# VectorE's wide operations in halves, x turned three blocks ahead, and a new order of GpSimd's sums: a scaled linear layer and a tanh recurrence in one kernel

## Chip, core and metric

The kernel runs on one core of one Trainium2 chip. Its time is the device time of one execution in microseconds, and the figure compared is the median of several executions. TensorE multiplies, VectorE (DVE), ScalarE (ACT) and GpSimd (POOL) work elementwise, and SyncE (SP) issues most DMAs.

## What is computed

x is (32, 512, 512): batch, time, features. Layer 0 is a linear layer that is scaled per sample; layer 1 is a recurrence over time, and both have a residual:

```python
ys = y * scale                                          # y: cond_1024
d = rsqrt(einsum('bi,io->bo', ys * ys, weight * weight) + EPS)
x = x + einsum('bsi,io->bso', x * ys[:, None, :], weight) * d[:, None, :]
xw = einsum('ntd,dh->nth', x, Wx) + b
h_next = tanh(xw_t + h_prev @ Wh)                       # 512 steps in time
x = x + hs
```

All in float32. The kernel gets its precision from products of float16 pairs (high and low parts): each product is three matmuls, hi times lo, hi times hi and lo times hi.

## The kernel before

**Tiles.** Features lie on the 128 partitions in FC = 4 chunks; batch (B = 32) and time lie in the free dimension. A block is STEPS = 16 time steps, thus 512 columns a chunk; there are NBLK = 32 blocks. A group is four steps, and a block has NG = 4 groups. `x_rows` and `x_t` hold two blocks each, by the block's parity.

**Pipeline.** Iteration i of `run_blocks` runs the 16 steps of the recurrence for block i (`rec`), the products of both layers for block i+1 (`prod`), the turning and scaling of x for block i+2 (`turn`), and the absolute maximum (`x_abs`, `bound`) for block i+3 (`bounded`). Iterations -2 and -1 are the setup. Iteration 30 has no `turn`, iteration 31 no `prod`.

**One step on TensorE** (its own `step`, then a unit of products). 16 cross products (L1011) of `wh_lo` with the high part of h; 16 products (L1030) of `wh_hi` with both parts of h, which wait for `h_lo_ready`; then a unit of six matmuls of 512 columns (L923 to L925), layer 0 in steps 0 to 7 and layer 1 in steps 8 to 15. After the recurrent products of step s come `pre_high` and `pre_cross` on VectorE (L629, L637), two tanh pairs on ScalarE (L757 gives the high part in float16, L758 the float32 value in PSUM) and `h_low` on VectorE (L646). TensorE takes these in step s+1.

**What else each engine does in a step** stands in tables from step to item, all at the top of the program. Each engine executes in program order.
- VectorE: "early" work stands between `pre_cross` and `h_low`, "late" work behind `h_low`. Early are `turn_out` (transpose of y, L613), `scale_out` (layer 0's product times zd_factor into `zd`, L589), `turn_in` (transpose of x into `x_t`, L580), all with 512 columns. `sum_out` (L596, 256 columns) is late. The eight small operations of `bound` are early or late.
- ScalarE, behind the tanhs of step s: `x1_high` (L745, high part of layer 1's input), `x_scale` (L738, in place in `x_t`), `x_abs_sum` (L727, with a read of the accumulator), `xs_high` (L717), `xw_out` (L751). In this order, each if its table names the step.
- GpSimd has no steps; it has one list per iteration: `scale_in` (L303) waits for `x_scale` of the group, `x1_sum` (L317) for `zd` of the chunk, `x1_low` (L322) for `x1_high`, `xs_low` (L309) for `xs_high`. Its order before: scale_in 0, x1_sum 0, scale_in 1, x1_low 0, x1_sum 1, scale_in 2, x1_low 1, x1_sum 2, x1_low 2, x1_sum 3, xs_low 0, x1_low 3, scale_in 3, xs_low 1 to 3.
- SP: `store(i-1, 1)`, `store(i, 0)`, `load(i+4)` in iteration i; the load waits until block i+2 is turned, since it takes the same rows.

`x1_high` waits for `x1_ready`, which GpSimd's `x1_sum` raises. `zd` has two buffers: `scale_out(n, m)` waits for `x1_sum(n, m-2)`.

Of the kernel before, what the change touches and what calls it, by code (L numbers as in the profile page):

```python
# [54 lines left out]
def cond_resid_kernel(nc, x, cond, w0, wx, wh, bias, out):  # L55
# [15 lines left out]
    with ExitStack() as ctx:  # L71
# [129 lines left out]

        TURN_LAST_AT = 5
# [24 lines left out]
        def _(sp):  # L227
# [8 lines left out]
            def load(n):  # L236

                if n >= 2:
                    sp.wait_ge(x_turned, (n - 1) * NG)
                    sp.wait_ge(x_abs_done, (n - 1) * NG)  # L240
                for q in range(NQ):
                    sp.dma_start(x_rows[quarter(q), n % 2].rearrange("p t c f -> p t (c f)"),
                                 x_blocks[n, q]).then_inc(x_loaded[n % 2], 16)

            def store(i, pair):

                sp.wait_ge(y_rows_ready, i * NG + 2 * pair + 2)
# [33 lines left out]
            for i in range(NBLK):  # L281
                block_body(i, i < NBLK - STAGES)
            sp.wait_ge(y_rows_ready, (NBLK - 1) * NG + 3)
            for q in range(NQ):
# [12 lines left out]
        def _(pool):  # L297
# [14 lines left out]
            def x1_sum(n, m, par):  # L312

                if m == 0:
                    pool.wait_ge(x_scaled, n * NG + NG)
                pool.wait_ge(zd_ready, n * FC + m + 1)
                g.tensor_tensor(x1[:, par, m, :], zd[:, m % 2, :], x_t[:, par, m].rearrange("p t b -> p (t b)"),  # L317
                                ALU.add).then_inc(x1_ready, 1)
# [11 lines left out]
            def block_body(i, rec, prod, turn, bound, par):  # L330
# [40 lines left out]
                if prod:  # L371
                    x1_low(i + 1, 1, 1 - par)
                    x1_sum(i + 1, 2, 1 - par)
                    x1_low(i + 1, 2, 1 - par)
                    x1_sum(i + 1, 3, 1 - par)
                if turn:
                    xs_low(i + 2, 0)
                if prod:
                    x1_low(i + 1, 3, 1 - par)
                if turn:  # L380
                    scale_in(i + 2, 3, par)
                    for grp in range(1, NG):
                        xs_low(i + 2, grp)
# [7 lines left out]
        def _(dve):  # L391
# [131 lines left out]
            def first_block():  # L523
# [18 lines left out]

                scale_out(0, 0)
                scale_out(0, 1)
                turn_in(1, 0, 1)
                bound(1, 0)
                scale_out(0, 2)
                bound(1, 1)
                bound(1, 2)
                wx_low(0)  # L550
                scale_out(0, 3)
# [4 lines left out]
                x1_low(1)  # L556
                turn_in(1, 1, 1)
                wx_low(2)
                x1_low(2)
                wx_low(3)  # L560
                x1_low(3)
                turn_in(1, 2, 1)
                turn_in(1, 3, 1)
                for k in range(FC):
                    wh_low(k)
                    bound(2, k)
                for k in range(FC, BOUND_OPS):
                    bound(2, k)
                link(v.tensor_tensor(first_down[:], wh_down, cond_down, ALU.mult))

            def turn_in(n, grp, par):

                if i_is(n, 0):
                    if grp == 0:
                        dve.wait_ge(x_first_half, NQ * 16)
# [4 lines left out]
                v.transpose(x_t[:, par, :, grp * GROUP:(grp + 1) * GROUP, :].rearrange("p c t b -> p t c b"),  # L580
                            x_rows[:, n % 2, grp * GROUP:(grp + 1) * GROUP]).then_inc(x_turned, 1)

            def scale_out(n, m):

                dve.wait_ge(z_done, n * FC + m + 1)

                if not (i_is(n, 0) and m < 2):
                    dve.wait_ge(x1_ready, n * FC + m - 1)
                v.tensor_tensor(zd[:, m % 2, :].rearrange("p (t b) -> p t b", t=STEPS),  # L589
                                mm_ps[m][:].rearrange("p (t b) -> p t b", t=STEPS), over_time(zd_factor[:, m, :], STEPS),  # L590
                                ALU.mult).then_inc(zd_ready, 1)
# [14 lines left out]

            def turn_out(i, grp):

                dve.wait_ge(y_ready, (i * NG + grp + 1) * 2)

                if grp % 2 == 0 and not i_is(i, 0):
                    dve.wait_ge(stored[grp // 2], i * (NQ * 16))
                v.transpose(y_rows[:, grp * GROUP:(grp + 1) * GROUP], y_t[:, grp % 2].rearrange("p c t b -> p t c b")).then_inc(y_rows_ready, 1)  # L613

# [34 lines left out]
            def block_body(i, rec, prod, turn, bounded, par):  # L649
# [13 lines left out]
                for s in range(STEPS):  # L663
                    n = i * STEPS + s
                    if rec:
                        if s == 0:
                            dve.wait_ge(xw_ready, i * FC + FC)
                        pre_high(n, 0, s, par)
                        pre_high(n, 1, s, par)
                        pre_cross(n, 0)  # L670
                        pre_cross(n, 1)
                        if s in TURN_OUT_AT and not (i_is(i, 0) and s == TURN_LAST_AT):
                            grp = TURN_OUT_AT[s]
                            turn_out(i - 1 if s == TURN_LAST_AT else i, grp)
# [19 lines left out]
                    if rec and not last:  # L694
                        if s % GROUP == GROUP - 1 and s != STEPS - 1:
                            sum_out(i, s // GROUP, 0)
                        if s % GROUP == 0 and s:
                            sum_out(i, s // GROUP - 1, 1)


                        if s < 2 and not i_is(i, 0):
                            sum_out(i - 1, NG - 1, s)
                    if bounded and s in BOUND_LATE_AT:
# [5 lines left out]
        def _(act):  # L709
# [20 lines left out]
            def x_scale(n, grp):  # L730
# [3 lines left out]
                if i_is(n, 0):  # L734
                    act.wait_ge(xs_ready, grp + 1)
                act.wait_ge(x_turned, n * NG + grp + 1)
                columns = x_t[:, n % 2, :, grp * GROUP:(grp + 1) * GROUP, :].rearrange("p c t b -> p c (t b)")
# [129 lines left out]
        def _(pe):  # L867
# [38 lines left out]
            def bound_sum(n):  # L906
# [6 lines left out]
                if n >= STAGES - 1:  # L913
                    pe.wait_ge(zd_ready, (n - 2) * FC + FC)
                pe.wait_ge(bound_part, n * BOUND_OPS + 3)
# [40 lines left out]
            def first_layer1():  # L956


                bound_sum(1)
                pe.wait_ge(zd_ready, FC)  # L960
                for k in range(FC):
# [24 lines left out]
            def layer1_unit(n, u):  # L986
# [9 lines left out]
                if half == 0:  # L996
                    pe.wait_ge(zd_ready, n * FC + m + 1)
                if half == 0 and m == FC - 1 and n + 2 < NBLK:
# [90 lines left out]
```

## Time and profile before

| | |
|---|---|
| median of 3 runs (lowest to highest) | 1204.5 us (1204.26 to 1205.18) |
| the profiled execution | 1203.41 us, span 1201.6 us, mean granted clock 0.99 |
| PE busy | 1173.4 us (98%) |
| PE weight loads busy | 785.1 us (65%) |
| DVE busy | 984.7 us (82%) |
| ACT busy | 750.7 us (62%) |
| POOL busy | 629.1 us (52%) |
| chain that ended last | PE 94%, DVE 2%, issue 1%, POOL 1%, ACT 1% |

The busy shares are means over the span. A matmul's end is modelled from the next one's start, so waits of some ten nanoseconds between matmuls do not show as idle time of TensorE; they are to be read from the distance between starts. The views used below are the page, the chain of waits, the timeline of single engines, the list of waits, the groups of instructions by line, and the busy times by stretch.

### The profile page before, as it was taken

How to read it: one execution, taken by the hardware profiler on the slowest of the kernel's cores; microseconds unless marked ns; L12 is line 12 of the kernel's file. 1: busy time of each engine (PE TensorE's matmuls, PEld its weight loads, DVE VectorE, ACT ScalarE, POOL GpSimd, SP SyncE). 2: the span in 40 equal slices, each digit the busy share in tenths (PEclk: the TensorE clock that was granted, in tenths of full speed). 3: DMA queues.
4: the chain of work that ended last, by engine and by line, in shares of the span. 5: the costliest groups of instructions: out<-in, count | busy, mean ns of one | idle time of the engine just before them, and what ended most of it. 6: DMA issues, size and time to landing. Idle time of an engine off the chain costs nothing.

```text
span 1201.6 us, 48079 instructions
## 1 busy us (share of the span) xinstructions
PE 1173.4 (98%) x19680; PEld 785.1 (65%) x19680; DVE 984.7 (82%) x4037; ACT 750.7 (62%) x2853; POOL 629.1 (52%) x520
## 2 busy tenths in 40 slices
PE   8689999999999999999999999999999999999997
PEld 6256666666666666666666666666666666666664
DVE  6678888888888888888888888888888888888777
ACT  5566666666666666666666666666666666665542
POOL 3755446555545655554565554565555456555420
PEclk8899999999999999999999999999999999999999
DMA  9013233213233312323321332332232333121012
GB/s 203 19 28 72 56 72 73 54 38 73 58 69 73 72 42 51 72 55 73 72 62 43 60 72 56 73 73 49 46 70 62 66 72 72 42 50 38 20 37 54
DMA packets 140187, 73.40 MB, mean 61 GB/s; under 512 B 7232, under 2 KB 138432, under 8 KB 139968
## 3 DMA queue, kind: packets, MB, share of 16 engines
q1 hardware_dynamic: 139040, 70.22, 26.7%
q8 instruction: 154, 2.52, 0.9%
q14 instruction: 65, 0.53, 0.2%
q10 hardware_dynamic: 928, 0.13, 0.1%
HBM read 36.77 MB, written 33.55 MB: 59 GB/s over the span
## 4 chain that ended last, share of the span: by engine, by line
PE 94%; DVE 2%; issue 1%; POOL 1%; ACT 1%; DVEq 0%; ACTq 0%; POOLq 0%
PE rec_ps L1030 22%; PE mm_ps L923 18%; PE mm_ps L925 18%; PE mm_ps L924 18%; PE rec_ps L1011 17%; DVE pre_hi L629 1%; PE mm_ps L879 1%; PE mm_ps L931 1%; POOL x L327 1%; PE h_ps L891 0%; POOL xw L327 0%; DVE pre L637 0%; ACT h_parts L757 0%; DVE x_lo L528 0%; POOL x L317 0%
## 5 line engine op out<-in xcount | busy, mean ns | idle before, releaser
L757 ACT ACTIVATE h_parts<-pre 128x64 f16<-128x64 f32 x1024 | 253.8, 248 | 416.5 <-DVE pre L637 416.5
L629 DVE SCALAR_TENSOR_TENSOR pre_hi<-rec_ps,downs,xw 128x64 f32<-128x64 f32 x1022 | 243.2, 279 | 150.4 <-PE rec_ps L1030 111.6
L1011 PEld LDWEIGHTS rec_ps<-h_parts,wh_lo 128*128 128x128 f16 x8192 | 279.3, 96 | 128.9 <-ACT h_parts L757 15.3
L1030 PE MATMUL rec_ps<-h_parts,wh_hi 128*128 128x64 f16 x8192 | 326.1, 193 | 1.1 <-issue 0.9
L1011 PE MATMUL rec_ps<-h_parts,wh_lo 128*128 128x32 f16 x8192 | 286.4, 176 | 2.3 <-DVE x_exp L427 1.3
L1030 PEld LDWEIGHTS rec_ps<-h_parts,wh_hi 128*128 128x128 f16 x8192 | 268.0, 98 | 3.8 <-issue 1.2
L303 POOL TENSOR_TENSOR xs<-x_t,ys_unit 128x512 f32<-128x512 f32 x124 | 158.4, 1277 | 208.4 <-ACT x_t L738 208.4
L637 DVE SCALAR_TENSOR_TENSOR pre<-rec_ps,downs,pre_hi 128x64 f32<-128x64 f32 x1022 | 238.4, 275 | 0.0
L309 POOL TENSOR_TENSOR xs_lo<-xs,xs_hi 128x512 f16<-128x512 f32 x126 | 146.9, 1166 | 169.5 <-ACT xs_hi L717 169.4
L646 DVE TENSOR_TENSOR h_parts<-h_ps,h_parts 128x64 f16<-128x64 f32 x1022 | 184.1, 209 | 39.8 <-ACT h_ps L758 30.9
L758 ACT ACTIVATE h_ps<-pre 128x64 f32<-128x64 f32 x1024 | 212.7, 208 | 0.0
L317 POOL TENSOR_TENSOR x<-zd,x_t 128x512 f32<-128x512 f32 x128 | 163.2, 1276 | 76.0 <-DVE zd L589 76.0
L923 PE MATMUL mm_ps<-xs_hi,w_lo 128*128 128x512 f16 x496 | 188.7, 380 | 0.7 <-issue 0.7
L924 PE MATMUL mm_ps<-xs_hi,w_hi 128*128 128x512 f16 x496 | 188.5, 380 | 0.6 <-issue 0.6
L925 PE MATMUL mm_ps<-xs_lo,w_hi 128*128 128x512 f16 x496 | 188.5, 380 | 0.4 <-issue 0.4
L923 PE MATMUL mm_ps<-x_hi,wx_lo 128*128 128x512 f16 x496 | 188.1, 379 | 0.0
L925 PE MATMUL mm_ps<-x_lo,wx_hi 128*128 128x512 f16 x496 | 187.9, 379 | 0.0
L924 PE MATMUL mm_ps<-x_hi,wx_hi 128*128 128x512 f16 x496 | 187.9, 379 | 0.0
L322 POOL TENSOR_TENSOR x_lo<-x,x_hi 128x512 f16<-128x512 f32 x124 | 143.7, 1158 | 62.9 <-ACT x_hi L745 59.6
L596 DVE SCALAR_TENSOR_TENSOR y_t<-x,x_down,h_ps 128x256 f32<-128x256 f32 (+1 forms) x257 | 119.5, 465 | 0.0
L751 ACT ACTIVATE xw<-mm_ps,bias_t,xw_down 128x512 f32<-128x512 f32 x128 | 97.7, 765 | 3.5
L738 ACT ACTIVATE x_t<-x_t,x_up 128x512 f32<-128x512 f32 x128 | 90.2, 707 | 5.6 <-DVE x_t L580 4.5
(112 smaller groups left out, 1051.4 us busy)
## 6 DMA issues: line engine op xcount, KB each, us to landing
out_dram<-y_rows SPq DMA_DIRECT2D x252, 128.0 KB, 2.4
x_rows<-in_x_dram SPq DMA_DIRECT2D x124, 256.0 KB, 5.6
x_rows<-in_x_dram SPq DMA_DIRECT2D x8, 128.0 KB, 3.7
w_raw<-in_L_cond_weight_dram SPq DMA_DIRECT2D x8, 128.0 KB, 4.7
wh_raw<-in_L_cond_Wh_dram SPq DMA_DIRECT2D x4, 256.0 KB, 7.0
wx_raw<-in_L_cond_Wx_dram SPq DMA_DIRECT2D x4, 256.0 KB, 10.0
out_dram<-y_rows SPq DMA_DIRECT2D x4, 64.0 KB, 1.7
out_dram<-y_rows SPq DMA_DIRECT2D x6, 32.0 KB, 1.6
```

The lines of the kernel that those rows point to most:

```text
L303: g.tensor_tensor(xs[:, grp], x_t[:, par, :, grp * GROUP:(grp + 1) * GROUP, :], ys_over_time, ALU.mult).then_inc(xs_ready, 1)
L317: g.tensor_tensor(x1[:, par, m, :], zd[:, m % 2, :], x_t[:, par, m].rearrange("p t b -> p (t b)"), ALU.add).then_inc(x1_ready, 1)
L629: v.scalar_tensor_tensor(out=pre_hi[:, HALVES[half]], in0=rec_ps[half][:, :, 0, 0:B], scalar=first_down[:] if i_is(n, 0) else wh_down, in1 ...
L637: v.scalar_tensor_tensor(out=pre[:, HALVES[half]], in0=rec_ps[half][:, :, 1, 0:B], scalar=first_down[:] if i_is(n, 0) else wh_down, in1=pr ...
L646: v.tensor_tensor(h_parts[:, HALVES[half], 1, :], h_ps[:, HALVES[half], s % (2 * GROUP), :], h_parts[:, HALVES[half], 0, :], ALU.subtract) ...
L757: a.activation(h_parts[:, HALVES[half], 0, :], pre[:, HALVES[half]], ACT.Tanh).then_inc(h_hi_ready[half], 1)
L758: a.activation(h_ps[:, HALVES[half], s % (2 * GROUP), :], pre[:, HALVES[half]], ACT.Tanh).then_inc(h_ready[half], 1)
L923: mm(mm_ps[m][:], w_l[:, k, cols(m)], v_h[:, k, :], start=(k == 0), stop=False)
L924: mm(mm_ps[m][:], w_h[:, k, cols(m)], v_h[:, k, :], start=False, stop=False)
L925: last = mm(mm_ps[m][:], w_h[:, k, cols(m)], v_l[:, k, :], start=False, stop=(k == FC - 1))
L1011: mm(rec_ps[half][:, m % 2, 1, 0:B], wh_lo[:, k, cols(m)], h_parts[:, k, 0, :], start=(m % 2 == 0 and k == 0), stop=False, skip_group_chec ...
L1030: last = mm(rec_ps[half][:, m % 2, :, 0:B], wh_hi[:, k, cols(m)], h_parts[:, k, :, :], start=False, stop=(m % 2 == 1 and k == FC - 1), ski ...
```

## The change

Every 512-column operation of VectorE in the loop (`turn_in`, `scale_out`, `turn_out`) is issued as two operations of 256 columns with an argument `half`, and the halves are put into two places, early in one step and late in the same or another. `sum_out` moves so that one late half or one sum stands in each step. Of block i+3, five halves of `turn_in` are issued in iteration i, steps 11 to 15; before, all of `turn_in` was one iteration later, for block i+2. `x_scale` of groups 1 and 2 moves from steps 2 and 4 to steps 1 and 2, that of group 0 from step 1 to step 0. `x1_high` of chunks 1 and 2 moves from steps 5 and 7 to steps 6 and 8. GpSimd's list gets a new order. Semaphore counts double where halves are counted. The core of the diff:

```diff
-        TURN_OUT_AT = {TURN_LAST_AT: 3, 7: 0, 10: 1, 13: 2}
-        SCALE_OUT_AT = {2: 0, 4: 1, 6: 2, 8: 3}
-        TURN_IN_AT = {0: 0, 1: 1, 3: 2, 9: 3}
-        BOUND_EARLY_AT, BOUND_LATE_AT = {12: 3, 14: 6}, {8: 0, 9: 1, 10: 2, 12: 4, 13: 5, 14: 7}
+        SUM_AT = {0: (3, 1), 3: (0, 0), 4: (0, 1), 7: (1, 0), 9: (1, 1), 11: (2, 0), 12: (2, 1), 15: (3, 0)}
+        TURN_OUT_EARLY_AT, TURN_OUT_LATE_AT = {1: (3, 0), 7: (0, 1), 10: (1, 0), 14: (2, 1)}, {1: (3, 1), 5: (0, 0), 10: (1, 1), 13: (2, 0)}
+        SCALE_OUT_EARLY_AT, SCALE_OUT_LATE_AT = {2: (0, 0), 4: (1, 0), 5: (1, 1), 6: (2, 0), 8: (3, 0)}, {2: (0, 1), 6: (2, 1), 8: (3, 1)}
+        LAST_TURN_AT = {0: (2, 1), 3: (3, 0), 9: (3, 1)}
+        TURN_IN_EARLY_AT, TURN_IN_LATE_AT = {11: (0, 0), 12: (0, 1), 13: (1, 0), 15: (2, 0)}, {14: (1, 1)}
+        BOUND_EARLY_AT, BOUND_LATE_AT = {9: 1, 10: 2, 12: 3, 13: 5, 14: 7}, {8: 0, 12: 4, 13: 6}
...
-        X_ABS_AT = {0: 0, 3: 1, 5: 2, 6: 3}
-        X_SCALE_AT = {1: 0, 2: 1, 4: 2, 10: 3}
-
-        X1_HIGH_AT = {3: 0, 5: 1, 7: 2, 9: 3}
+        X_ABS_AT = {0: 0, 1: 1, 3: 2, 7: 3}
+        X_SCALE_AT = {0: 0, 1: 1, 2: 2, 10: 3}
+
+        X1_HIGH_AT = {3: 0, 6: 1, 8: 2, 9: 3}
...
                 if turn:
-                    scale_in(i + 2, 0, par)
+                    for grp in range(3):
+                        scale_in(i + 2, grp, par)
                 if prod:
                     x1_sum(i + 1, 0, 1 - par)
-                if turn:
-                    scale_in(i + 2, 1, par)
-                if prod:
                     x1_low(i + 1, 0, 1 - par)
                     x1_sum(i + 1, 1, 1 - par)
-                if turn:
-                    scale_in(i + 2, 2, par)
+                    x1_sum(i + 1, 2, 1 - par)
                     x1_low(i + 1, 1, 1 - par)
-                    x1_sum(i + 1, 2, 1 - par)
-                    x1_low(i + 1, 2, 1 - par)
-                    x1_sum(i + 1, 3, 1 - par)
                 if turn:
                     xs_low(i + 2, 0)
                 if prod:
+                    x1_low(i + 1, 2, 1 - par)
+                    x1_sum(i + 1, 3, 1 - par)
                     x1_low(i + 1, 3, 1 - par)
                 if turn:
                     scale_in(i + 2, 3, par)
...
+                for grp in range(3):
+                    turn_in(2, grp, 0)
+                    if grp < 2:
+                        turn_in(2, grp, 1)
                 link(v.tensor_tensor(first_down[:], wh_down, cond_down, ALU.mult))
 
-            def turn_in(n, grp, par):
+            def turn_in(n, grp, half):
...
-                elif grp == 0:
+                elif grp == 0 and half == 0:
                     dve.wait_ge(x_loaded[n % 2], (n // 2 + 1) * (NQ * 16))
+                    if n > 1:
+                        dve.wait_ge(x1_ready, (n - 1) * FC)
+                ts = slice(grp * GROUP + half * GROUP // 2, grp * GROUP + (half + 1) * GROUP // 2)
+                v.transpose(x_t[:, n % 2, :, ts, :].rearrange("p c t b -> p t c b"),
+                            x_rows[:, n % 2, ts]).then_inc(x_turned, 1)
...
-                        if s in TURN_OUT_AT and not (i_is(i, 0) and s == TURN_LAST_AT):
-                            grp = TURN_OUT_AT[s]
-                            turn_out(i - 1 if s == TURN_LAST_AT else i, grp)
-                    if prod and s in SCALE_OUT_AT:
-                        scale_out(i + 1, SCALE_OUT_AT[s])
-                    if turn and s in TURN_IN_AT:
-                        turn_in(i + 2, TURN_IN_AT[s], par)
+                        if s in TURN_OUT_EARLY_AT:
+                            grp, half = TURN_OUT_EARLY_AT[s]
+                            if grp < 3 or not i_is(i, 0):
+                                turn_out(i if grp < 3 else i - 1, grp, half)
+                    if prod and s in SCALE_OUT_EARLY_AT:
+                        scale_out(i + 1, *SCALE_OUT_EARLY_AT[s])
+                    if turn and s in LAST_TURN_AT:
+                        turn_in(i + 2, *LAST_TURN_AT[s])
+                    if bounded and s in TURN_IN_EARLY_AT:
+                        turn_in(i + 3, *TURN_IN_EARLY_AT[s])
```

`scale_out`, `turn_out` and `turn_in` issue a half each, with the waits of the whole at half 0. The late halves and `SUM_AT` stand behind `h_low`. In the setup the halves follow each other, and five halves of `turn_in` for block 2 are added ahead of `first_down`.

## Rows read from the trace of the kernel before

**Rows 1.** The page: granted TensorE clock in 40 slices of the span, in tenths.
```profile
PEclk8899999999999999999999999999999999999999
```

**Rows 2.** The chain of waits: start us, us, what; starts of the cross products.
```profile
562.93 0.39 PE rec_ps L1011 x16
...
593.83 0.39 PE rec_ps L1011 x16
...
596.04 0.39 PE rec_ps L1011 x16
...
598.20 0.39 PE rec_ps L1011 x16
...
600.36 0.42 PE rec_ps L1011 x16
...
602.69 0.39 PE rec_ps L1011 x16
```

**Rows 3.** Timeline of VectorE, steps 10 and 11: start, us, operation, count, [idle before].
```profile
585.91 0.47 DVE L629 SCALAR_TENSOR_TENSOR pre_hi<-rec_ps,downs,xw 128x64 f32<-128x64 f32 x2 [0.37 <-PE rec_ps L1030]
...
586.68 0.70 DVE L613 STREAM_TRANSPOSE y_rows<-y_t 128x512 f32<-128x512 f32 x1
587.31 0.32 DVE L646 TENSOR_TENSOR h_parts<-h_ps,h_parts 128x64 f16<-128x64 f32 x2
...
588.11 0.48 DVE L629 SCALAR_TENSOR_TENSOR pre_hi<-rec_ps,downs,xw 128x64 f32<-128x64 f32 x2 [0.40 <-PE rec_ps L1030]
...
589.22 0.52 DVE L646 TENSOR_TENSOR h_parts<-h_ps,h_parts 128x64 f16<-128x64 f32 x2 [0.25 <-ACT h_ps L758]
589.65 0.47 DVE L596 SCALAR_TENSOR_TENSOR y_t<-x,x_down,h_ps 128x256 f32<-128x256 f32 x1
```

**Rows 4.** Timeline of VectorE in the last block, which has no products.
```profile
1168.67 0.48 DVE L629 SCALAR_TENSOR_TENSOR pre_hi<-rec_ps,downs,xw 128x64 f32<-128x64 f32 x2
...
1170.74 0.47 DVE L629 SCALAR_TENSOR_TENSOR pre_hi<-rec_ps,downs,xw 128x64 f32<-128x64 f32 x2 [0.45 <-PE rec_ps L1030]
```

**Rows 5.** Timeline of VectorE at the end: a transpose of 256 columns and its successor.
```profile
1196.87 0.43 DVE L623 STREAM_TRANSPOSE y_rows<-y_t 128x256 f32<-128x256 f32 x1
1197.23 0.61 DVE L596 SCALAR_TENSOR_TENSOR y_t<-x,x_down,h_ps 128x128 f32<-128x128 f32 x2
```

**Rows 6.** Groups by line: one operation of `bound`; busy us, mean ns, idle before.
```profile
L430 DVE TENSOR_SCALAR x_exp<-x_exp 128x1 int32<-128x1 int32 x32 | 4.7, 147 | 0.1
```

**Rows 7.** Timeline of ScalarE in steps 1, 3 and 8 of a block.
```profile
567.35 0.71 ACT L738 ACTIVATE x_t<-x_t,x_up 128x512 f32<-128x512 f32 x1
...
571.16 0.26 ACT L757 ACTIVATE h_parts<-pre 128x64 f16<-128x64 f32 x1 [0.90 <-DVE pre L637]
...
571.77 0.61 ACT L745 ACTIVATE x_hi<-x 128x512 f16<-128x512 f32 x1
572.29 0.61 ACT L727 ACTIVATE abs_out<-x_rows 128x512 bf16<-128x512 f32 x1
572.81 0.18 ACT L727 ACTIVATION_READ_ACCUMULATOR abs_out<-x_rows 128x1 f32 x1
...
582.79 0.61 ACT L717 ACTIVATE xs_hi<-xs 128x512 f16<-128x512 f32 x1
```

**Rows 8.** Timeline of GpSimd in the same block.
```profile
568.14 1.27 POOL L303 TENSOR_TENSOR xs<-x_t,ys_unit 128x512 f32<-128x512 f32 x1 [5.59 <-ACT x_t L738]
...
583.03 1.27 POOL L317 TENSOR_TENSOR x<-zd,x_t 128x512 f32<-128x512 f32 x1 [0.59 <-DVE zd L589]
584.26 1.16 POOL L309 TENSOR_TENSOR xs_lo<-xs,xs_hi 128x512 f16<-128x512 f32 x1
```

**Rows 9.** The list of waits, ScalarE: us in total, times, longest us.
```profile
ACT x_hi L745 <- POOL x L317: 5.9, 2, 3.2
```

**Rows 10.** Busy times by stretch: TensorE busy (instructions), granted clock, DMA share, GB/s.
```profile
62.00:64.00 2.00, 0.00 (x1) 1.00 0.88 148
...
68.00:70.00 2.00, 2.00 (x6) 0.50 0.00 0
```

More of the change, by code:

```diff
@@ L238, in load @@
                 if n >= 2:
-                    sp.wait_ge(x_turned, (n - 1) * NG)
+                    sp.wait_ge(x_turned, (n - 1) * NG * 2)
                     sp.wait_ge(x_abs_done, (n - 1) * NG)
@@ L245, in store @@
             def store(i, pair):
-                sp.wait_ge(y_rows_ready, i * NG + 2 * pair + 2)
+                sp.wait_ge(y_rows_ready, (i * NG + 2 * pair + 2) * 2)
                 for q in range(NQ):
@@ L282, in _ @@
                 block_body(i, i < NBLK - STAGES)
-            sp.wait_ge(y_rows_ready, (NBLK - 1) * NG + 3)
+            sp.wait_ge(y_rows_ready, ((NBLK - 1) * NG + 3) * 2)
             for q in range(NQ):
@@ L315, in x1_sum @@
                     pool.wait_ge(x_scaled, n * NG + NG)
-                pool.wait_ge(zd_ready, n * FC + m + 1)
+                pool.wait_ge(zd_ready, (n * FC + m + 1) * 2)
                 g.tensor_tensor(x1[:, par, m, :], zd[:, m % 2, :], x_t[:, par, m].rearrange("p t b -> p (t b)"),
@@ L381, in block_body @@
                     scale_in(i + 2, 3, par)
+                if turn:
                     for grp in range(1, NG):
@@ L472, in setup_first_products @@
                 turn_in(0, 0, 0)
+                turn_in(0, 0, 1)
                 turn_in(0, 1, 0)
+                turn_in(0, 1, 1)
                 setup_scale(COND)
@@ L476, in setup_first_products @@
                 turn_in(0, 2, 0)
+                turn_in(0, 2, 1)
                 turn_in(0, 3, 0)
+                turn_in(0, 3, 1)
                 link(v.tensor_scalar(ys_unit[:], cond_up_t[:], 2.0 ** -15, None, ALU.mult))
@@ L541, in wh_low @@
                                     ALU.subtract).then_inc(wh_ready, 1)
-                scale_out(0, 0)
-                scale_out(0, 1)
+                scale_out(0, 0, 0)
+                scale_out(0, 0, 1)
+                scale_out(0, 1, 0)
+                scale_out(0, 1, 1)
+                turn_in(1, 0, 0)
                 turn_in(1, 0, 1)
                 bound(1, 0)
-                scale_out(0, 2)
+                scale_out(0, 2, 0)
+                scale_out(0, 2, 1)
                 bound(1, 1)
@@ L550, in first_block @@
                 wx_low(0)
-                scale_out(0, 3)
+                scale_out(0, 3, 0)
+                scale_out(0, 3, 1)
                 x1_low(0)
@@ L556, in first_block @@
                 x1_low(1)
+                turn_in(1, 1, 0)
                 turn_in(1, 1, 1)
@@ L561, in first_block @@
                 x1_low(3)
+                turn_in(1, 2, 0)
                 turn_in(1, 2, 1)
+                turn_in(1, 3, 0)
                 turn_in(1, 3, 1)
@@ L577, in turn_in, with scale_out @@
                         dve.wait_ge(x_loaded[0], NQ * 16)
-                elif grp == 0:
+                elif grp == 0 and half == 0:
                     dve.wait_ge(x_loaded[n % 2], (n // 2 + 1) * (NQ * 16))
[L580 to L587, printed above, removed]
+                    if n > 1:
[3 more added lines that the diff above has]
+                            x_rows[:, n % 2, ts]).then_inc(x_turned, 1)
+            def scale_out(n, m, half):
+                if half == 0:
+                    dve.wait_ge(z_done, n * FC + m + 1)
+                if half == 0 and not (i_is(n, 0) and m < 2):
                     dve.wait_ge(x1_ready, n * FC + m - 1)
-                v.tensor_tensor(zd[:, m % 2, :].rearrange("p (t b) -> p t b", t=STEPS),
-                                mm_ps[m][:].rearrange("p (t b) -> p t b", t=STEPS), over_time(zd_factor[:, m, :], STEPS),
+                ts, at = slice(half * HALF, (half + 1) * HALF), slice(half * HALF * B, (half + 1) * HALF * B)
+                v.tensor_tensor(zd[:, m % 2, at].rearrange("p (t b) -> p t b", t=HALF),
+                                mm_ps[m][:, at].rearrange("p (t b) -> p t b", t=HALF), over_time(zd_factor[:, m, :], HALF),
                                 ALU.mult).then_inc(zd_ready, 1)
@@ L605, in sum_out, with turn_out @@
                 add_state(n, HALVES[half], grp * GROUP, grp % 2 * GROUP, GROUP)
-            def turn_out(i, grp):
-                dve.wait_ge(y_ready, (i * NG + grp + 1) * 2)
-                if grp % 2 == 0 and not i_is(i, 0):
+            def turn_out(i, grp, half):
+                if half == 0:
+                    dve.wait_ge(y_ready, (i * NG + grp + 1) * 2)
+                if half == 0 and grp % 2 == 0 and not i_is(i, 0):
                     dve.wait_ge(stored[grp // 2], i * (NQ * 16))
-                v.transpose(y_rows[:, grp * GROUP:(grp + 1) * GROUP], y_t[:, grp % 2].rearrange("p c t b -> p t c b")).then_inc(y_rows_ready, 1)
+                at, ts = grp * GROUP + half * GROUP // 2, slice(half * GROUP // 2, (half + 1) * GROUP // 2)
+                v.transpose(y_rows[:, at:at + GROUP // 2],
+                            y_t[:, grp % 2, :, ts].rearrange("p c t b -> p t c b")).then_inc(y_rows_ready, 1)
             def sum_end(c, part):
@@ L694, in block_body @@
                     if rec and not last:
[L695 to L702, printed above, removed]
+                        if s in SUM_AT and not (i_is(i, 0) and s == 0):
+                            grp, half = SUM_AT[s]
+                            sum_out(i if s else i - 1, grp, half)
+                        if s in TURN_OUT_LATE_AT:
+                            grp, half = TURN_OUT_LATE_AT[s]
+                            if grp < 3 or not i_is(i, 0):
+                                turn_out(i if grp < 3 else i - 1, grp, half)
+                    if prod and s in SCALE_OUT_LATE_AT:
+                        scale_out(i + 1, *SCALE_OUT_LATE_AT[s])
+                    if bounded and s in TURN_IN_LATE_AT:
+                        turn_in(i + 3, *TURN_IN_LATE_AT[s])
                     if bounded and s in BOUND_LATE_AT:
@@ L735, in x_scale @@
                     act.wait_ge(xs_ready, grp + 1)
-                act.wait_ge(x_turned, n * NG + grp + 1)
+                act.wait_ge(x_turned, (n * NG + grp + 1) * 2)
                 columns = x_t[:, n % 2, :, grp * GROUP:(grp + 1) * GROUP, :].rearrange("p c t b -> p c (t b)")
@@ L913, in bound_sum @@
                 if n >= STAGES - 1:
-                    pe.wait_ge(zd_ready, (n - 2) * FC + FC)
+                    pe.wait_ge(zd_ready, (n - 1) * FC * 2)
                 pe.wait_ge(bound_part, n * BOUND_OPS + 3)
@@ L959, in first_layer1 @@
                 bound_sum(1)
-                pe.wait_ge(zd_ready, FC)
+                pe.wait_ge(zd_ready, FC * 2)
                 for k in range(FC):
@@ L996, in layer1_unit @@
                 if half == 0:
-                    pe.wait_ge(zd_ready, n * FC + m + 1)
+                    pe.wait_ge(zd_ready, (n * FC + m + 1) * 2)
                 if half == 0 and m == FC - 1 and n + 2 < NBLK:
```

3 lines of the change are left out of this document (1 added, 2 removed).

## The prediction

> **What bounds the kernel now.** I read the page first: the granted clock is at nine tenths or more from 60 us on [rows 1], and TensorE's busy share says only that there is no long hole. So the next view is the chain of waits, and in it the starts of the 16 cross products of a step (L1011), one group per step. The reader is to see that a block of 16 steps takes 598.20 - 562.93 = 35.27 us, and that its steps are of three lengths [rows 2]: 2.16 us (steps 15 and 0: 596.04 to 598.20 to 600.36), 2.21 us (step 14: 593.83 to 596.04), 2.33 us (step 1: 600.36 to 602.69). The long ones are exactly those whose preceding step has a 512-column VectorE operation between `pre_cross` and `h_low`: by TURN_IN_AT, SCALE_OUT_AT and TURN_OUT_AT the steps 0 to 10 and 13, so steps 1 to 11 and 14 are long and 12, 13, 15, 0 short. VectorE's timeline shows why [rows 3]: in step 10 the transpose starts 0.77 after `pre_hi` (586.68 - 585.91) and `h_low` 1.40 after it (587.31); in step 11, with nothing there, `h_low` starts at 1.11 (589.22 - 588.11), released by ScalarE. The 0.29 late costs TensorE 0.04 to 0.05, since its hi products wait for `h_low`. Step 1 loses 0.17, because ScalarE's last `xw_out` has already made step 0 late. Where TensorE has fewer products to do (last block, [rows 4]) a step takes 1170.74 - 1168.67 = 2.07: the recurrence itself (VectorE, tanh, cross, hi) needs 2.07 and TensorE's work 2.16. So there is 0.09 of slack: a tanh that starts more than 0.09 late is lost time of TensorE, one for one.
>
> **The change, part by part, per block.** Halves: a 256-column transpose holds VectorE for 1197.23 - 1196.87 = 0.36 until the next operation starts, a 512-column one for 0.63 (587.31 - 586.68) [rows 3, 5]. Of the product with zd_factor no half is in the trace; its whole is as long as the transpose's, and I take the same for its half. After the change every step has one half early and one half or one sum late. Early: the next operation can start at 0.77 + 0.36 = 1.13 after `pre_hi`, against the 1.11 at which ScalarE releases `h_low` anyway. 0.02 against the 0.29 that cost 0.04: I take nothing, upper bound 0.02 a step. With a bound operation behind it (steps 9, 10, 12, 13, 14; 0.15 each [rows 6]) `h_low` comes at 1.28, still ahead of 1.40. Saved: 11 steps x 0.044 = 0.48, and 0.17 in step 1: **0.65 us a block**; 16 x 2.16 with what `bound_sum` adds in step 11 is 34.62, and 35.27 - 34.62 is the same 0.65. Bounds 0.35 to 0.65. Late: `h_low` ends and the late operation starts 1.54 after `pre_hi` (589.65 - 588.11), is 0.47 long, so VectorE is free at 2.01 of 2.16: 0.15 are spare, and cover one bound operation (steps 8, 12, 13). Priced at nothing; without that cover it costs what exceeds 0.15.
>
> A rule of the Trainium skill speaks against this. The trace has 0.36 for half and 0.63 for the whole, 0.09 more for each pair, 1.1 us of VectorE a block for 12 pairs. The Trainium skill (VectorE: DVE Perf Modes, section on the TRN2 errata) says that a fixed cost is paid per instruction and advises tiles of 512 elements or more; its formula gives 327 ns for 256 columns and 594 for 512, an estimate of 0.7 us a block. By either the time comes out the same as long as VectorE has room.
>
> x turned ahead: five halves of block i+3 move from steps 0 and 1 of the next iteration to steps 11 to 15. Their new wait (`x1_ready`, for the sums that read the same half of `x_t`) stands ahead of step 11 and is over by then (below). They let ScalarE scale groups 0, 1, 2 in steps 0, 1, 2 and not 1, 2, 4. SP's queue: `store(i, 0)` waits for the late half of step 10, not an early one, so it and the load behind it are some 0.5 later (estimate from the offsets above); the block that is loaded is first read in step 0 of the next block, over 12 us on. Nothing.
>
> **GpSimd's new order is the part that costs.** Call the start of ScalarE's first tanh of step s T(s). `x1_high` and the rest of ScalarE's programme starts 0.61 after it (571.77 - 571.16); x_hi and x_abs each hold it 0.52 (x_hi and xs_hi are 0.61 long to their end), the accumulator's read 0.18; `x_scale` is 0.71 long [rows 7]. GpSimd starts 0.08 after ScalarE's end (567.35 + 0.71, 568.14), a sum or `scale_in` is 1.27, a subtraction 1.16, and behind each other they overlap 0.04 (583.03 + 1.27, 584.26) [rows 7, 8].
>
> (a) `scale_in(2)` now stands ahead of `x1_sum(0)`, and ScalarE's `x1_high(0)` stays in step 3. `x_scale(2)` is T(2)+0.61 to 1.32, `scale_in(2)` 1.40 to 2.67, `x1_sum(0)` 2.63 to 3.91, which is T(3)+1.75. (zd is ready at T(2)+1.4 and is not the limit.) So `x1_high(0)` starts at T(3)+1.83, not 0.61, `x_abs(2)` behind it at 2.35, its read at 2.87, the end at 3.05. The tanh of step 4 is due at T(3)+2.16: 0.89 late, less 0.09 slack, **0.80 lost**. Queued behind the waiting `x1_high(0)` is exactly that tanh, and TensorE waits for it.
>
> (b) `x1_sum(3)` now stands behind `xs_low(0)` and `x1_low(2)`, and `x1_high(3)` stays in step 9. `x1_high(2)` is at T(8)+0.61, `xs_high(0)` 1.13 to 1.74, `xs_low(0)` 1.82 to 2.98, `x1_low(2)` 2.94 to 4.10, `x1_sum(3)` 4.06 to 5.33, `x1_high(3)` starts at 5.41 and lets the tanh of step 10 go at 5.93. It is due at 4.32: 1.61 late, **1.52 lost**. Before, the sum ran at 583.03, ahead of `xs_low(0)`, and ScalarE in the whole trace waited for this sum twice, both in the setup [rows 8, 9].
>
> The other two conversions are in time: `x1_sum(1)` ends near T(5)+1.9 and is wanted at T(6)+0.6, `x1_sum(2)` near T(7)+0.5 and is wanted at T(8)+0.6. The turning in step 11 finds `x1_sum(3)` long done (T(8)+5.3 against about T(8)+8). A block where both happen ends 0.80 + 1.52 - 0.65 = **1.67 later**. Both need scaling and products in the same iteration, which are iterations 0 to 29: 30 x 1.67 = 50.1. Iteration 30 has no scaling and only gains, 0.4. In the last block four 512-column turns stop a chain that has no slack, some 0.14 each: 0.5 gained (from the difference of 2.21 and 2.07). Setup: five more halves stand ahead of `first_down`, 5 x 0.36 = 1.8, beside TensorE's slow products; between 0 and 2 with the splits, I take 1. Sum: 50.1 - 0.4 - 0.5 + 1 = 50.2. The profiled execution had 1203.4 (span 1201.6 and 1.8 around it), the median of the runs 1.1 more: 1203.4 + 50.2 + 1.1 = 1254.7, say **1254.5**. Bounds of the terms: slack up to 0.2 instead of 0.09 for each wait (2.1 a block), handoffs and back-to-back overlap up to 0.13 more in sum (2.45), gain 0.45 to 0.65: 1.45 to 2.0 a block, 1247 to 1266.
>
> **Rivals.** *Faster, the conversions never wait.* ScalarE's queue reaches `x1_high(3)` and finds its sum there, as in the trace of before. Only the 0.65 a block and the last block's gain remain: 1204.5 - 20 = **1184**. It decides if three GpSimd operations fit between `xs_high(0)` and the moment at which ScalarE must go on: until 4.32 - 0.52 - 0.08 + 0.09 = T(8)+3.81 from 1.82, so 2.0 us for 3.5 us of work (and, for (a), 0.5 for a sum of 1.27). For it: nothing in the rows; against it: GpSimd's rows do not vary. It would need an order in the code that I have misread. *One wait only*, (b) without (a): 0.87 a block, **1230**. *The clock.* After a stretch in which TensorE did nothing (62 to 64 us) the granted clock was 0.50 from 68 to 70, its level of 1.2 GHz [rows 10]. If the 1.5 us hole of (b) did that once a block, at least 2 us of work at half rate would cost 1.0 or more each: **1285**. Against it: that idle stretch was longer, and in the main loop TensorE is busy the rest of the time. *VectorE becomes the bound.* If a half holds it for its whole 0.44 and not 0.36, late and early, a step needs 2.01 + 0.08 + 0.08 = 2.17 and with the bound operations 2.3: up to 0.5 a block more, **1270**. It decides from 0.15 a step.
>
> **How the numbers follow.** Forecast 0.73, no wait 0.09, one wait 0.06, the clock 0.05, VectorE 0.07. The range takes in the forecast's bounds, the one-wait case and VectorE's: 1229 to 1270. A difference of 0.2% is about what a measurement of this kernel can tell from none. Faster by more than that is the no-wait case, with a little for a misjudged pair of waits, 0.10; the same 0.03, where one wait, the smaller, meets the gain; slower 0.87.
>
> **What would show it.** In the list of waits a row of ScalarE's x_hi (L745's successor) behind GpSimd's sum, some 60 times, 1.2 and 2.6 us each, 110 us or so in all; without it the forecast falls. The cross products' starts: steps 4 to 5 and 10 to 11 of 2.9 to 3.0 and 3.7, all others 2.16; steps of 2.21 would tell that the halves are not hidden. VectorE's busy share per step up by 0.07, its h_low released by ScalarE in every step. The clock row full from 80 us on.

## The result, and the profile after

The changed kernel takes 1245.79 us (median of 4, 1244.05 to 1245.87) against 1204.38 before: ratio 1.034, 95% interval 1.0322 to 1.0357. It is 41.4 us slower; 50 were forecast. The time lies in the stated range (1229 to 1270), and 1 us below the bounds that the terms of the forecast alone had been given (1247 to 1266). The profiled execution took 1245.87 us, with a span of 1244.1.

The page of the changed kernel: busy time (share of the span) and instructions by engine, the granted clock in tenths, and the chain that ended last.

```profile
PE 1170.8 (94%) x19680; PEld 768.5 (62%) x19680; DVE 1039.3 (84%) x4420; ACT 746.7 (60%) x2853; POOL 628.8 (51%) x520
...
PEclk7889999999999999999999999999999999999999
...
PE 58%; POOL 18%; ACT 13%; DVE 5%; issue 4%; DMA 0%; ACTq 0%; POOLq 0%; DVEq 0%
```

The busy times from 200 to 1000 us (TensorE, its weight loads, VectorE, ScalarE, GpSimd; granted clock, DMA share, GB/s):

```profile
200.00:1000.00 800.00, 764.97 (x13244) 504.77 (x13239) 682.05 (x2959) 496.57 (x1914) 419.83 (x349) 1.00 0.27 60
```

The chain says most: TensorE had 94% of it before, now 58%, and GpSimd and ScalarE have 31% together. The busy times of ScalarE and GpSimd have hardly moved, so they do no more work; something waits for them. The clock's row is as full from the fourth slice on as it was [rows 1], and the granted clock from 200 to 1000 us is 1.00, its upper level of 2.4 GHz.

The starts of the cross products (L1040 now) in TensorE's timeline, with the idle time before them in brackets; they answer to [rows 2]. 620.33 is step 0 of a block, 622.49 step 1, and so on to step 11; 657.05 is step 0 of the next.

```profile
620.33 0.56 PE L1040 MATMUL rec_ps<-h_parts,wh_lo 128*128 128x32 f16 x16
...
622.49 0.58 PE L1040 MATMUL rec_ps<-h_parts,wh_lo 128*128 128x32 f16 x16
...
624.68 0.55 PE L1040 MATMUL rec_ps<-h_parts,wh_lo 128*128 128x32 f16 x16
...
629.00 0.55 PE L1040 MATMUL rec_ps<-h_parts,wh_lo 128*128 128x32 f16 x16
...
631.69 0.66 PE L1040 MATMUL rec_ps<-h_parts,wh_lo 128*128 128x32 f16 x16 [0.36 <-ACT h_parts L786]
...
633.96 0.56 PE L1040 MATMUL rec_ps<-h_parts,wh_lo 128*128 128x32 f16 x16
...
636.12 0.56 PE L1040 MATMUL rec_ps<-h_parts,wh_lo 128*128 128x32 f16 x16
...
642.61 0.55 PE L1040 MATMUL rec_ps<-h_parts,wh_lo 128*128 128x32 f16 x16
...
646.11 0.66 PE L1040 MATMUL rec_ps<-h_parts,wh_lo 128*128 128x32 f16 x16 [1.18 <-ACT h_parts L786]
...
657.05 0.55 PE L1040 MATMUL rec_ps<-h_parts,wh_lo 128*128 128x32 f16 x16
```

A block takes 657.05 - 620.33 = 36.72 us, 1.45 more than the 35.27 of before. Nearly all steps are now 2.16 (633.96 to 636.12), step 1 is 2.19 where it was 2.33, and two pairs are long: steps 4 and 5 with 2.69 and 2.27, step 10 with 3.50 (642.61 to 646.11) and step 11 behind it with 2.29. The other iterations that scale and multiply repeat this within 0.02, but for three: in iteration 29 step 4 is 2.16; in iteration 0 step 0 is 4.23 and step 1 2.53, at the low clock; and in iteration 16 step 0 is 3.53, with a hole of 1.19 in TensorE's products for which the trace names no releaser. Single holes of that kind, at step 0 of iterations 2, 11, 16 or 25 for the most part, stand in the kernel before too (2.5 us in all, 1.3 here). What they come from is not shown. They make differences of 1 to 2 us between the profiled executions.

The chain of waits of the changed kernel around step 10, then around step 4 (start us, us, what):

```profile
603.88 0.55 ACT x_hi L774
604.43 0.53 ACT xs_hi L746
...
605.03 1.16 POOL xs_lo L311
606.19 1.11 POOL x_lo L324
607.30 1.24 POOL x L319
...
608.56 0.63 ACT x_hi L774
609.19 0.16 ACT h_parts L786
...
609.39 0.66 PE rec_ps L1040 x16
...
627.72 1.27 POOL xs L305
628.99 1.24 POOL x L319
...
630.25 0.63 ACT x_hi L774
630.88 0.61 ACT abs_out L756 x2
631.49 0.15 ACT h_parts L786
...
631.69 0.66 PE rec_ps L1040 x16
```

Upper part: from `xs_high(0)` the chain goes through three operations of GpSimd, `xs_low(0)`, `x1_low(2)` and `x1_sum(3)`, to `x1_high(3)`, the tanh and the cross products, operation by operation as (b) of the prediction has it. Lower part: `scale_in(2)`, `x1_sum(0)`, `x1_high(0)`, `x_abs`, tanh, as in (a). The tanhs of steps 3 and 4, then of steps 9 and 10, in ScalarE's timeline:

```profile
628.50 0.26 ACT L786 ACTIVATE h_parts<-pre 128x64 f16<-128x64 f32 x1 [0.85 <-DVE pre L660]
...
631.40 0.24 ACT L786 ACTIVATE h_parts<-pre 128x64 f16<-128x64 f32 x1
...
642.10 0.26 ACT L786 ACTIVATE h_parts<-pre 128x64 f16<-128x64 f32 x1 [0.42 <-DVE pre L660]
...
645.82 0.24 ACT L786 ACTIVATE h_parts<-pre 128x64 f16<-128x64 f32 x1
```

The tanh of step 4 starts 2.90 after that of step 3 where 2.16 is due, that of step 10 3.72 after that of step 9: 0.74 and 1.56 late. The list of waits, ScalarE's row for the sum, which answers to [rows 9] (total, times, longest):

```profile
ACT x_hi L774 <- POOL x L319: 115.6, 63, 3.3
```

### The profile page after: what moved, and what is told of

Same layout as the page of the kernel before. It is cut to its first block, busy times and chain, and to the rows that moved or that the text cites. A ratio compares the mean times of both kernels' runs of the same rounds, so it can differ in the third digit from the quotient of the medians.

```text
span 1244.1 us, 48492 instructions
## 1 busy us (share of the span) xinstructions
PE 1170.8 (94%) x19680; PEld 768.5 (62%) x19680; DVE 1039.3 (84%) x4420; ACT 746.7 (60%) x2853; POOL 628.8 (51%) x520
## 4 chain that ended last, share of the span: by engine, by line
PE 58%; POOL 18%; ACT 13%; DVE 5%; issue 4%; DMA 0%; ACTq 0%; POOLq 0%; DVEq 0%
PE rec_ps L1059 13%; PE rec_ps L1040 13%; PE mm_ps L952 10%; PE mm_ps L954 10%; PE mm_ps L953 10%; POOL x L319 6%; POOL xs L305 6%; ACT x_hi L774 4%; ACT h_parts L786 3%; DVE pre_hi L652 3%; POOL xs_lo L311 3%; POOL x_lo L324 3%; ACT x_t L767 2%; ACT abs_out L756 2%; ACT xs_hi L746 1%
## 5 line engine op out<-in xcount | busy, mean ns | idle before, releaser
L1040 PEld LDWEIGHTS rec_ps<-h_parts,wh_lo 128*128 128x128 f16 x8192 | 278.3, 96 | 191.5 <-ACT h_parts L786 90.9
L1040 PE MATMUL rec_ps<-h_parts,wh_lo 128*128 128x32 f16 x8192 | 292.5, 177 | 48.4 <-ACT h_parts L786 46.1
L1059 PE MATMUL rec_ps<-h_parts,wh_hi 128*128 128x64 f16 x8192 | 321.4, 193 | 0.0
L669 DVE TENSOR_TENSOR h_parts<-h_ps,h_parts 128x64 f16<-128x64 f32 x1022 | 219.5, 216 | 91.7 <-ACT h_ps L787 65.4
L774 ACT ACTIVATE x_hi<-x 128x512 f16<-128x512 f32 x128 | 79.5, 621 | 115.6 <-POOL x L319 115.6
L635 DVE STREAM_TRANSPOSE y_rows<-y_t 128x256 f32<-128x256 f32 x254 | 110.2, 434 | 0.2 <-issue 0.2
```

What stands on the lines that cost most here:

```text
L669: v.tensor_tensor(h_parts[:, HALVES[half], 1, :], h_ps[:, HALVES[half], s % (2 * GROUP), :], h_parts[:, HALVES[half], 0, :], ALU.subtract) ...
L1040: mm(rec_ps[half][:, m % 2, 1, 0:B], wh_lo[:, k, cols(m)], h_parts[:, k, 0, :], start=(m % 2 == 0 and k == 0), stop=False, skip_group_chec ...
L1059: last = mm(rec_ps[half][:, m % 2, :, 0:B], wh_hi[:, k, cols(m)], h_parts[:, k, :, :], start=False, stop=(m % 2 == 1 and k == FC - 1), ski ...
```

## The experiments

Two theories. **W**: the time is lost where ScalarE's programme, which holds the tanh of the next step, waits for a sum that GpSimd has put behind other work; the halves themselves save what [rows 2] promised. **V**: it is VectorE's, which has twelve instructions more a block, and the waits only show where it comes out. Each kernel differs from the one named by the diff alone. The interval is that of the ratio to the kernel before.

### The third sum first

```diff
                     x1_low(i + 1, 1, 1 - par)
+                if prod:
+                    x1_low(i + 1, 2, 1 - par)
+                    x1_sum(i + 1, 3, 1 - par)
                 if turn:
                     xs_low(i + 2, 0)
                 if prod:
-                    x1_low(i + 1, 2, 1 - par)
-                    x1_sum(i + 1, 3, 1 - par)
                     x1_low(i + 1, 3, 1 - par)
```

> The changed kernel, with GpSimd's x1_low(2) and x1_sum(3) ahead of xs_low(0) again. Theory (ScalarE's queue waits for a sum that GpSimd has put behind other work): in the changed kernel the tanh of step 10 starts 1.56 late and steps 10 and 11 are 1.34 and 0.10 longer than they need be, 1.445 a block, and this goes in 30 iterations: 1245.8 - 43.3 = 1202.5, and x_hi's waits behind GpSimd's sum fall from about 63 to about 33 long ones. Rival (the time is VectorE's, with 24 instructions of 256 columns in place of 12 of 512, and the waits are only where it shows): the same as the changed kernel, 1246.

Measured: 1202.31 us, ratio 0.9984 (0.9975 to 0.9993). Steps 10 and 11 are 2.16 and 2.19 again, steps 4 and 5 stay long. `x1_high(3)` in ScalarE's timeline, and its row in the list of waits:

```profile
622.93 0.63 ACT L775 ACTIVATE x_hi<-x 128x512 f16<-128x512 f32 x1 [0.89 <-POOL x L319]
...
ACT x_hi L775 <- POOL x L319: 66.4, 63, 3.3
```

There are still 63 waits and not some 33: the total has fallen by 49, but ScalarE still waits 0.89 for chunk 3 in step 9, and nothing is lost, since the tanh of step 10 is not due yet. V falls: the twelve instructions are all still there. A wait of ScalarE costs only what it delays.

### The first sum first

```diff
-                    for grp in range(3):
+                    for grp in range(2):
                         scale_in(i + 2, grp, par)
                 if prod:
                     x1_sum(i + 1, 0, 1 - par)
+                if turn:
+                    scale_in(i + 2, 2, par)
+                if prod:
                     x1_low(i + 1, 0, 1 - par)
```

> The changed kernel, with x1_sum(0) ahead of scale_in(2). Theory: the sum ends about T(3)+0.5, x1_high(0) doesn't wait, and the 0.53 and 0.10 that steps 4 and 5 lose go, in 29 iterations: 1245.8 - 18.4 = 1227.4; steps 10 and 11 stay at 3.50 and 2.29. Rival (VectorE): 1246.

Measured: 1227.06 us, ratio 1.019 (1.0176 to 1.0204). Steps 4 and 5 are 2.16 both, step 10 is 3.50. As W has it; V's 1246 falls here too.

### What stands behind the wait

```diff
-        X_ABS_AT = {0: 0, 1: 1, 3: 2, 7: 3}
+        X_ABS_AT = {0: 0, 1: 1, 4: 2, 7: 3}
```

> The changed kernel, with the second-to-last x_abs_sum moved from step 3 to step 4 of ScalarE's list and GpSimd's order as changed. Theory: x1_high(0) still waits 1.1 us for its sum, but only its own 0.54 stands behind the wait, so the tanh of step 4 is 0.13 late instead of 0.74, and the loss of 0.64 falls to 0.03 to 0.1: about 1228. In iteration 29, which has no x_abs_sum, the changed kernel's step 4 is already 2.16. Rival (the length of the wait itself is what costs, 1.1 us each time): no less than 1244.

Measured: 1228.15 us, ratio 1.0197 (1.0183 to 1.0211). ScalarE's timeline in step 3, and its row in the list of waits:

```profile
621.61 0.63 ACT L774 ACTIVATE x_hi<-x 128x512 f16<-128x512 f32 x1 [1.09 <-POOL x L319]
622.14 0.24 ACT L786 ACTIVATE h_parts<-pre 128x64 f16<-128x64 f32 x1
...
ACT x_hi L774 <- POOL x L319: 115.3, 63, 3.3
```

The wait is as long as ever, 1.09, and the total (115.3) is that of the changed kernel (115.6), yet 17.6 us are gone. Only 0.53 of x_hi stands between the wait and the tanh, not that and the 0.61 of `x_abs`. So neither the length of a wait nor the sum of a row of waits is its price; the lateness of the next tanh is. This is also why iteration 29, which has no `x_abs`, lost nothing in step 4.

### Both sums first

Both diffs of the first two experiments in one kernel.

> The changed kernel with both sums moved ahead, x1_sum(0) before scale_in(2) and x1_sum(3) before xs_low(0). Theory: both waits go and what the halves save is left: 1245.8 - 43.3 - 18.4 = 1184, faster than the kernel before (1204.4) by 20, every step 2.16 but step 1 (2.19) and step 11 (2.19). Rival (the halves cost VectorE as much as they save): no faster than 1204.

Measured: 1184.74 us, ratio 0.9834 (0.982 to 0.9847), 20 us faster than the kernel before. Starts of the cross products of steps 4 to 6 and 10 to 12, and the busy times from 200 to 1000 us (TensorE, its weight loads, VectorE, ScalarE, GpSimd; granted clock, DMA share, GB/s):

```profile
598.68 0.56 PE L1044 MATMUL rec_ps<-h_parts,wh_lo 128*128 128x32 f16 x16
...
600.84 0.56 PE L1044 MATMUL rec_ps<-h_parts,wh_lo 128*128 128x32 f16 x16
...
603.00 0.55 PE L1044 MATMUL rec_ps<-h_parts,wh_lo 128*128 128x32 f16 x16
...
611.65 0.56 PE L1044 MATMUL rec_ps<-h_parts,wh_lo 128*128 128x32 f16 x16
...
613.81 0.55 PE L1044 MATMUL rec_ps<-h_parts,wh_lo 128*128 128x32 f16 x16
...
616.00 0.55 PE L1044 MATMUL rec_ps<-h_parts,wh_lo 128*128 128x32 f16 x16
...
200.00:1000.00 800.00, 798.82 (x14045) 535.96 (x14041) 719.05 (x3135) 527.56 (x2027) 442.12 (x369) 1.00 0.29 63
```

Steps 4, 5 and 10 are 2.16 (598.68, 600.84, 603.00; 611.65 to 613.81), step 11, with `bound_sum`, is 2.19 (613.81 to 616.00), and so is step 1; a block is 34.64. VectorE is busy 719 of 800 us, 90%, and is still not what sets the time. So the halves in their new places save what they should, and the two sums had taken it and 41 us more. The 20 us are the gain of the whole rearrangement, with x turned and scaled earlier; no run separates its parts, except that halves in their old places cost time (below).

### The conversion later, not the sum earlier

```diff
-        X1_HIGH_AT = {3: 0, 6: 1, 8: 2, 9: 3}
+        X1_HIGH_AT = {3: 0, 6: 1, 8: 2, 10: 3}
```

> The changed kernel with x1_high(3) moved from step 9 to step 10 of ScalarE's list; GpSimd's order as changed. Theory: the tanh of step 10 is no longer late, but the sum still ends about T(10)+1.0, so x1_high(3) ends near T(10)+1.6 and x1_low(3) near T(11)+0.7, and TensorE wants that chunk at about T(11)-0.1 in step 11: it now waits 0.8 to 0.95 there instead of losing 1.445. 30 x 0.5 to 0.6 is won: 1245.8 - 17 = 1229, with a wait of TensorE for x1_low and few long waits of ScalarE for the sum of chunk 3. Rival (only ScalarE's queue matters, so freeing it is as good as putting the sum first): 1202.5.

Measured: 1232.05 us, ratio 1.0234 (1.0219 to 1.0249): 13.7 won, where 17 were expected and 43 are there to be had. TensorE's timeline and its row in the list of waits:

```profile
600.51 0.56 PE L1040 MATMUL rec_ps<-h_parts,wh_lo 128*128 128x32 f16 x16
...
603.03 0.38 PE L952 MATMUL mm_ps<-x_hi,wx_lo 128*128 128x512 f16 x1 [0.82 <-POOL x_lo L324]
...
603.68 0.55 PE L1040 MATMUL rec_ps<-h_parts,wh_lo 128*128 128x32 f16 x16
...
PE mm_ps L952 <- POOL x_lo L324: 25.2, 31, 0.9
```

ScalarE goes on in time and step 10 is 2.16, but now TensorE itself waits, in the middle of step 11's products, for `x1_low(3)`: step 11 takes 3.17 (600.51 to 603.68), 0.98 more than with both sums first. That is 0.46 a block less than the 1.44 of the changed kernel, where 0.5 to 0.6 was expected. It happens in iteration 30 too (0.57 there), which the changed kernel passed without loss. The rival falls: the late sum has two users, and freeing one leaves the other.

### The price of the split alone

The kernel before, each of the three operations as two halves in the same, early place (shown for one):

```diff
-                v.transpose(x_t[:, par, :, grp * GROUP:(grp + 1) * GROUP, :].rearrange("p c t b -> p t c b"),
-                            x_rows[:, n % 2, grp * GROUP:(grp + 1) * GROUP]).then_inc(x_turned, 1)
+                for half in range(2):
+                    ts = slice(grp * GROUP + half * GROUP // 2, grp * GROUP + (half + 1) * GROUP // 2)
+                    v.transpose(x_t[:, par, :, ts, :].rearrange("p c t b -> p t c b"),
+                                x_rows[:, n % 2, ts]).then_inc(x_turned, 1)
```

> The kernel before, with each 512-column operation of VectorE issued as two halves in one place, early: the price of the split alone. Theory (h_low after an early whole is already past the point from which lateness costs one for one): two transposed halves hold VectorE 0.72 against 0.63, two of the product 0.66 against 0.60; 8 x 0.09 + 4 x 0.06 = 0.96 a block, 31 blocks: 1204.3 + 30 = 1234. By the estimate from the Trainium skill (VectorE: DVE Perf Modes, formula of the errata section), 0.06 a pair, it would be 1204.3 + 22 = 1226. Rival (the split costs nothing where VectorE isn't busy all the time): 1204.

Measured: 1227.28 us, ratio 1.0197 (1.018 to 1.0214). VectorE's timeline, and the cross products behind it:

```profile
568.46 0.76 DVE L619 STREAM_TRANSPOSE y_rows<-y_t 128x256 f32<-128x256 f32 x2
569.14 0.32 DVE L653 TENSOR_TENSOR h_parts<-h_ps,h_parts 128x64 f16<-128x64 f32 x2
...
579.70 0.75 DVE L593 TENSOR_TENSOR zd<-mm_ps,zd_factor 128x256 f32<-128x256 f32 x2
580.36 0.35 DVE L653 TENSOR_TENSOR h_parts<-h_ps,h_parts 128x64 f16<-128x64 f32 x2
...
568.89 0.55 PE L1018 MATMUL rec_ps<-h_parts,wh_lo 128*128 128x32 f16 x16
...
571.15 0.55 PE L1018 MATMUL rec_ps<-h_parts,wh_lo 128*128 128x32 f16 x16
```

Two transposed halves hold VectorE for 569.14 - 568.46 = 0.68, not 0.72: 0.05 more than the whole's 0.63 [rows 3]. Two halves of the product hold it for 580.36 - 579.70 = 0.66, as expected, where the whole held it for 0.60 (569.63 - 569.03 in the kernel before). The step is 2.26 (568.89 to 571.15) where it was 2.21, and a block 36.01 where it was 35.27, 0.74 for 12 pairs: 0.06 a pair, 23 us in all. The rival's 1204 falls. The direction was right, the 0.09 too much. The Trainium skill (VectorE: DVE Perf Modes, the errata section) states a fixed cost per instruction: 58 cycles at 0.96 GHz, 0.06 a pair, for operations that read SBUF, and 120 cycles, 0.125 a pair, for those that read PSUM. The eight transposed pairs agree with the first figure. The four pairs of the product read PSUM, and the 0.06 measured for them does not agree with the second. So the 22 us that were estimated from it took the SBUF figure for all twelve pairs, and came close to the 23 measured by that; with both figures the estimate is 0.98 a block, 30 us, no nearer than the 0.09. In the kernel with both sums first the halves are paid for on VectorE as well, but in two places, and that does not set the time.

### The setup's turns in an idle place

The kernel with both sums first, and:

```diff
                 for k in range(FC):
                     wh_low(k)
+                    if k == 0:
+                        for grp in range(3):
+                            turn_in(2, grp, 0)
+                            if grp < 2:
+                                turn_in(2, grp, 1)
                     bound(2, k)
...
-                for grp in range(3):
-                    turn_in(2, grp, 0)
-                    if grp < 2:
-                        turn_in(2, grp, 1)
                 link(v.tensor_tensor(first_down[:], wh_down, cond_down, ALU.mult))
```

> The version with both sums moved ahead, and the five halves of block 2 in the setup moved from ahead of first_down to behind the first wh_low, where VectorE waits 4.8 us for x_abs. Theory: first_down and the first pre_hi come some 1.8 earlier, of which 1.0 to 1.9 was not hidden: 1184.7 - 1.5 = 1183.2. Rival (TensorE's slow products of step 0 cover them): 1184.7.

Measured: 1183.04 us, ratio 0.9829 (0.9814 to 0.9844), an interval that holds the 0.9834 of the version without it. The first two starts of the cross products, of this kernel and then of the one with both sums first:

```profile
66.32 0.55 PE L1045 MATMUL rec_ps<-h_parts,wh_lo 128*128 128x32 f16 x16 [1.32 <-DVE x_exp L429]
...
70.55 0.62 PE L1045 MATMUL rec_ps<-h_parts,wh_lo 128*128 128x32 f16 x16
```

```profile
67.99 0.55 PE L1044 MATMUL rec_ps<-h_parts,wh_lo 128*128 128x32 f16 x16 [1.32 <-DVE x_exp L429]
...
72.13 0.56 PE L1044 MATMUL rec_ps<-h_parts,wh_lo 128*128 128x32 f16 x16
```

The five halves lie ahead of both starts in this kernel and between them in the one with both sums first, and the distance is 4.23 without them and 4.14 with them. So they cost nothing in step 0: TensorE's products at the low clock (granted clock 0.50 from 69 to 72 us in the one with both sums first) cover them, and the rival is right there. The 1.7 by which the first start differs is made earlier in the setup, ahead of the place that the diff touches, and among the nine profiled executions this start lies anywhere from 65.9 to 68.0. Of the 2.7 us between the two profiled executions (1184.74 and 1182.02) this is 1.7, and the single holes at step 0 of later iterations, fewer in the second, are another 1.2. So nothing of the difference is seen to come from the move; as the intervals overlap, a gain of 1 or 2 us is not excluded.

## Why the prediction was right, and by what its terms were off

- **What bounds.** Right: the steps' lengths are set by TensorE's work of 2.16, and by `h_low` or the tanh where one is late.
- **The halves.** 0.65 a block was predicted, 35.27 - 34.64 = 0.63 came with both sums first. The difference is step 1, 2.19 and not 2.16. No step of 2.21 is left, so the early half is hidden, and the late one as well. The last block's steps are 2.07 throughout, as foretold. In step 9 `h_low` starts behind half and bound operation without loss.
- **(a), the sum of chunk 0.** Right in mechanism and size of the wait (1.09; 1.2 said), too large as a term: 0.89 late and 0.80 lost was said. The tanh of step 4 started 0.74 late (631.40 - 628.50 = 2.90, where 2.16 was due). The handoff from GpSimd to ScalarE is 0.02 (628.99 + 1.24, 630.25) and not the 0.08 that I had taken from the other direction, and the accumulator's read holds ScalarE less than its own length. Steps 4 and 5 lost 0.53 + 0.11 = 0.64. And it comes 29 times, not 30: the prediction had `x_abs` in its own sum, but missed that iteration 29 has none. That is 18.6 us for 24.
- **(b), the sum of chunk 3.** 1.61 late and 1.52 lost was said; 1.56 late and 1.34 + 0.10 = 1.44 lost (steps 10 and 11) was measured, again by the handoffs. 30 times: 43.2 us for 45.6.
- **The sum.** 28 whole blocks at 1.45 to 1.46 are 40.7, where 1.67 each had been set. Iteration 29 adds 0.8 and iteration 0 1.9; iteration 30 and the last block give back 0.5 and 0.6 (0.4 and 0.5 said); the single holes are 1.2 less than before. With a first start that is 1.2 later (65.89 before, 67.09 after) this makes 42.3, against 42.5 between the two profiled executions. Setup: the term of 1 fails as a cause. The later first start is within the spread just told and is made ahead of the five halves, and the halves themselves are hidden. What was mis-sized is above all (a).
- **The rivals.** No wait at all: refuted by the chain, and the 1184 worked out for it came, to 0.7 us, when the experiment took both waits away. One wait only, 1230: the experiment without (a) gave 1227. The clock: the granted clock is 1.00 from 200 to 1000 us, with holes of 1.18 us in TensorE's work once a block. VectorE as the bound: it is not, even at 90% busy.
- **The signs.** The list of waits was to have some 60 waits of 1.2 and 2.6, 110 us in all; it has 63, of 1.09 and 2.53 in the block shown, 115.6 in all. Steps 4 and 10 were to be 2.9 to 3.0 and 3.7 and are 2.69 and 3.50, too long in the forecast as (a) and (b) are. Two signs missed. VectorE's busy time rose by 0.11 a step and not by 0.07 (984.7 to 1039.3 us over 512 steps). And `h_low` is not released by ScalarE in every step: VectorE waits for it there only 82 times in 512 steps; in most of the others `h_low` starts straight behind the half, which ends about when ScalarE does. That costs nothing, since those steps are 2.16 too.
- **The estimate of 0.7 us.** It takes the SBUF figure of the Trainium skill's formula (VectorE: DVE Perf Modes, the errata section) for all twelve pairs, though four read PSUM (see the price of the split alone). No term hung on it.

## What to carry to other kernels

When an order written out by hand is changed, follow each new neighbour in an engine's list to who takes its result and at which place of its own list, and price the lateness of what stands behind that place, not the wait. A result that has two users must be early for both: moving one user later only hands the wait to the other. Splitting an operation pays where it opens a second gap to put the half in, and costs its overhead where the halves stay together.

## What the runs showed that I had not expected

- The slack is nearly one number for three lengths: tanhs 0.12 (with `x_abs` moved), 0.74 and 1.56 late cost 0.02, 0.64 and 1.44, thus 0.10 to 0.12 less. The loss shows in two steps. Most of it stands before the cross products: they start 0.50 after a tanh that is in time (628.50, 629.00) and 0.29 after a late one (631.40, 631.69), so 0.21 of the lateness is taken up there. In the next step 0.11 of that is given back, since the products of `wh_hi`, which wait for `h_low`, start 0.51 behind the cross products in place of 0.40.
- What a 256-column transpose holds depends on its successor: 0.36 ahead of `h_low` and 0.32 ahead of another of its kind (0.68 for both). Placed apart, the halves are busy 0.43 each, a pair 0.17 more than the whole's 0.70, but hold VectorE only 0.09 more. So the busy share of VectorE rises by more than the time for which it is held.
- Six of the kernels, the changed one among them, have the same setup, and their profiled executions reach the first cross products between 66.3 and 68.0 us.
